# Expert weights scaled by a constant, the norm's factor moved to the rows, and one expert prepared ahead of the keys

## What was changed

GpSimd multiplies an expert's whole buffer by 64 in one operation. The factor of the norm goes onto the rows, in VectorE's scaling by the reciprocal root; for that its row is broadcast into the tile that held the bias of the values, by a DMA after the last use of that bias. The splits for the router no longer multiply by it. Expert 0 is loaded before the rows are quantised, and cut ahead of the keys of the first batch; each batch then cuts three. The two raw buffers change places.

```diff
-CUT_WITH = (3, 3, 3, 4)
+CUT_WITH = (3, 3, 3, 3)
...
         def raw_buffer(n):
-            return n % 2 if n < STORED else 1
+            return (n + 1) % 2 if n < STORED else 1
...
             sp.wait_ge(ffn0_added, CHUNKS)
             sp.dma_start(mask, a["mask"].rearrange("b (t p) l -> p b t l", p=P)).then_inc(xw_loaded, 16)
+            load_expert(sp, a, 0)
             sp.wait_ge(src_ready, 4)
-            for n in range(2):
-                load_expert(sp, a, n)
+            load_expert(sp, a, 1)
             for n in range(STORED):
                 sp.wait_ge(e_cut_ready, n + 1)
                 sp.dma_start(e_store[CUT_ORDER[n]], e_cut[n % 2]).then_inc(e_kept[n % 2], 16)
-                if n + 2 <= STORED:
+                if n + 2 < STORED:
                     load_expert(sp, a, n + 2)
+            load_expert(sp, a, STORED)
...
+            sp.wait_ge(xv_ready, TB * B)
+            sp.dma_start(bv[:, :], a["ff_ln_row"].partition_broadcast(P)).then_inc(const_loaded, 16)
             sp.wait_ge(proj, 12 * B)
...
             def scaled_weights(n, dst):
-                parts = dst.rearrange("p (k c) -> p k c", k=KB)
-                src = e_raw[raw_buffer(n)].rearrange("p (k c) -> p k c", k=KB)
-                for k in range(KB):
-                    nc.gpsimd.tensor_scalar(parts[:, k, 0:2 * D], src[:, k, 0:2 * D], ff_ln_w[:, k:k + 1], WS,
-                                            ALU.mult, ALU.mult)
-                return nc.gpsimd.tensor_scalar(parts[:, :, 2 * D:], src[:, :, 2 * D:], WS, 1.0, ALU.mult, ALU.mult)
+                return nc.gpsimd.tensor_scalar(dst, e_raw[raw_buffer(n)], WS, 1.0, ALU.mult, ALU.mult)
...
+            def cut_expert(n):
+                cut_hi(n)
+                cut_scaled(n)
+                cut_lo(n)
+
+            pool.wait_ge(src_ready, 4)
+            cut_expert(0)
             for b in range(B):
...
-                for n in range(sum(CUT_WITH[:b]), sum(CUT_WITH[:b + 1])):
-                    cut_hi(n)
-                    cut_scaled(n)
-                    cut_lo(n)
+                for n in range(1 + sum(CUT_WITH[:b]), 1 + sum(CUT_WITH[:b + 1])):
+                    cut_expert(n)
...
-            split_hi(4, ff_ln_w)
+            split_hi(4, None)
...
             def rms_scale(n):
                 vec.wait_ge(rstd_ready, n + 1)
+                vec.wait_ge(const_loaded, CONSTS + 16)
                 for t in range(T):
-                    last = nc.vector.tensor_scalar(work[:, t, :], xn[:, t, :], rstd2[:, t:t + 1], None, ALU.mult)
+                    last = nc.vector.scalar_tensor_tensor(work[:, t, :], xn[:, t, :], rstd2[:, t:t + 1], bv[:, :],
+                                                          ALU.mult, ALU.mult)
...
-            split_lo(4, ff_ln_w)
+            split_lo(4, None)
```

More of the change, by code:

```diff
@@ L160, in build @@
         ln_w = sb("ln_w", [P, KB], F32)
-        ff_ln_w = sb("ff_ln_w", [P, KB], F32)
         cos = sb("cos", [P, TB, HD], F32)
@@ L631, in _ @@
                          a["w_proj_t"].rearrange("(j p) d -> p j d", p=P)).then_inc(w0_loaded[2], 16)
-            consts = [(ones_col, "ones_col"), (neg_dup, "neg_dup"), (bq, "bq"), (bk, "bk"), (ln_w, "ln_w"), (ff_ln_w, "ff_ln_w")]
+            consts = [(ones_col, "ones_col"), (neg_dup, "neg_dup"), (bq, "bq"), (bk, "bk"), (ln_w, "ln_w")]
             for t, name in consts:
@@ L710, in _ @@
             sp.wait_ge(stored, 16 * B)
-        CONSTS = 12 * 16
+        CONSTS = 11 * 16
         @block.gpsimd
@@ L2308, in inputs_for @@
     c["ln_w"] = cols(f("L1_ffn_ln_w"))
-    c["ff_ln_w"] = cols(f("L1_ffn_ff_ln_w"))
+    c["ff_ln_row"] = f("L1_ffn_ff_ln_w")
     c["xwq"] = slots(f("L1_xattn_wq"))
```

## The program it belongs to

```python
def _rms(x, w):
    return x * jax.lax.rsqrt(jnp.mean(x * x, -1, keepdims=True) + EPS) * w
...
x = x + o @ wo
h = _rms(x, ff_ln_w)
logits = h @ wg
topv, topi = jax.lax.top_k(logits, TOP_K)
...
a = jax.nn.silu(jnp.einsum('bsd,edh->bseh', h, w1)) * jnp.einsum('bsd,edh->bseh', h, w3)
y = jnp.einsum('bseh,ehd->bsed', a, w2)
moe = jnp.einsum('bsed,bse->bsd', y, weights)
return x + moe
```

## Baseline

| what | value |
|---|---|
| time, median of 3 runs | 768.54 us (766.11 to 772.21) |
| the profiled execution: its time, its span | 766.18 us, 764.0 us |
| TensorE busy | 610.3 us (80%) |
| VectorE busy | 559.0 us (73%) |
| ScalarE busy | 444.2 us (58%) |
| GpSimd busy | 487.1 us (64%) |
| chain that ended last | TensorE 42%, VectorE 22%, GpSimd 14%, ScalarE 10%, issue 8%, DMA 3% |

### Profiler output for the unedited kernel

How to read it: one execution, slowest core, us unless ns; L and a number is a source line. 1 busy time by engine, 2 the same in 40 slices (tenths; PEclk the granted TensorE clock), 3 DMA queues, 4 the chain that set the end, 5 groups by cost and what they waited for, 6 DMA issues and landing times.

```text
span 764.0 us, 16417 instructions
## 1 busy us (share of the span) xinstructions
PE 610.3 (80%) x5410; PEld 423.2 (55%) x5410; DVE 559.0 (73%) x1888; ACT 444.2 (58%) x1224; POOL 487.1 (64%) x517
## 2 busy tenths in 40 slices
PE   0248997469788776789799889899998889999970
PEld 0014666246566554466477667677785446666640
DVE  5999758967877999877478758777875755555545
ACT  4923633049678652666556676686683537766640
POOL 1050755239989895398769859876743247777750
PEclk9867998699999999999899999999999999999995
DMA  9500130125555262023502342241251923333327
GB/s 305 207 1 1 39 127 1 56 82 167 166 165 165 84 202 89 1 54 59 96 18 56 59 81 43 42 78 22 57 180 30 401 60 101 108 108 107 104 89 275
DMA packets 80394, 78.04 MB, mean 102 GB/s; under 512 B 49280, under 2 KB 70528, under 8 KB 79680
## 3 DMA queue, kind: packets, MB, share of 16 engines
q1 hardware_dynamic: 74720, 62.30, 27.9%
q0 software_dynamic: 4512, 12.71, 5.7%
q10 hardware_dynamic: 1088, 2.10, 0.8%
HBM read 47.53 MB, written 18.55 MB: 86 GB/s over the span
## 4 chain that ended last, share of the span: by engine, by line
PE 42%; DVE 22%; POOL 14%; ACT 10%; issue 8%; DMA 3%; SPq 0%; ACTq 0%; DVEq 0%; POOLq 0%
PE ps L2251 8%; PE ps L1929 6%; PE ps L2274 4%; ACT arena L1102 4%; PE ps L2151 4%; POOL arena L867 3%; PE ps L2134 3%; PE ps L2167 3%; ACT arena L1010 3%; POOL arena L861 2%; PE ps L1894 2%; PE ps L1986 2%; POOL arena L802 1%; PE ps L2263 1%; PE ps L2226 1%
## 5 line engine op out<-in xcount | busy, mean ns | idle before, releaser
L867 POOL TENSOR_TENSOR arena<-arena,tiny 128x512 f32<-128x512 f32 x64 | 95.3, 1488 | 57.9 <-DVE tiny L1619 57.7
L1102 ACT ACTIVATE arena<-arena,tiny 128x128 f32<-128x128 f32 (+1 forms) x256 | 112.5, 443 | 0.5
L1607 DVE CUSTOM_DVE_ANT_0 arena<-ps,causal 128x128 f32<-128x128 f32 (+1 forms) x256 | 75.9, 353 | 14.7 <-issue 14.7
L2251 PE MATMUL ps<-arena 128*128 (+1 forms) x282 | 68.7, 380 | 0.7 <-issue 0.4
L1929 PE MATMUL ps<-arena,xt_hi 128*128 128x512 f16 x192 | 58.1, 384 | 8.8 <-ACT arena L1062 6.5
L902 POOL DMA_INDIRECT arena<-h_store,arena x47 | 45.8, 974 | 29.9 <-DVE arena L1746 15.8
L2151 PE MATMUL ps<-arena 128*64 128x128 f32 x768 | 56.1, 280 | 10.4 <-DVE arena L1623 5.7
L1615 DVE COPY arena<-ps 128x512 f32<-128x512 f32 x64 | 44.2, 691 | 26.8 <-PE ps L2134 24.2
L1760 DVE SCALAR_TENSOR_TENSOR ps<-ps,arena 128x256 f32<-128x256 f32 x47 | 20.3, 433 | 53.8 <-ACT arena L1166 53.8
L908 POOL DMA_INDIRECT y_store<-arena x47 | 46.4, 987 | 19.0 <-issue 11.6
L1010 ACT ACTIVATE arena<-arena 128x256 f32<-128x256 f32 x128 | 54.7, 509 | 2.7 <-DVE arena L1508 2.4
(11 more groups left out here) (313 smaller groups left out, 1729.6 us busy)
## 6 DMA issues: line engine op xcount, KB each, us to landing
e_store<-arena SPq DMA_DIRECT2D x13, 768.0 KB, 4.3
arena<-e_store SPq DMA_DIRECT2D x13, 768.0 KB, 9.1
work<-w_dram SPq DMA_DIRECT2D x27, 256.0 KB, 4.6
xn<-w_dram SPq DMA_DIRECT2D x21, 256.0 KB, 4.6
arena<-w_gate_up_t_dram SPq DMA_DIRECT2D x2, 1024.0 KB, 9.1
arena<-wq_dram SPq DMA_DIRECT2D x2, 1024.0 KB, 8.1
arena<-wo_dram SPq DMA_DIRECT2D x2, 1024.0 KB, 5.4
arena<-y_store SPq DMA_DIRECT2D x4, 512.0 KB, 8.9
```

What stands on the lines that cost most here:

```text
L867: nc.gpsimd.tensor_tensor(p, p, arec[:, u % 4, :].unsqueeze(2).broadcast_to([P, GH, L]), ALU.mult)\
L1102: nc.scalar.activation(p, p, ACT.Exp, bias=anm[:, u % 4, h:h + 1], scale=-1.0, accum_out=asum[:, u % 4, h:h + 1]).then_inc(a_exp, 1)
L1607: last = nc.vector.tensor_tensor_reduce(ap_[u % 4][:, h, 0:L], head_scores(u, h), causal[:, S - L:S], 1.0, 3.4e38, ALU.add, ALU.min, anm[: ...
L2251: last = mm(ps[:, 2 + i % 2, :], xg[:, i % 2, x_half * KB + k, :], weights(hidden_weights(slot, w_half, k), i), start=(n == 0), stop=(n == 5))
```

## A guess before measuring

Bound: a chain through ScalarE's exponentials, then VectorE's quantising of the output rows (about 256 to 300 us). Gains of 5.3, 1.5 and 0.2 us less a 0.5 us cost make 6.5 us less: 762.0 us, between 758.0 and 766.5.

## Measured

Run time went down by 1.0%.

| what | before | changed |
|---|---|---|
| first timing, median | 769.32 us (6 runs) | 761.66 us (6 runs), ratio 0.990 (0.9875 to 0.9926) |
| second timing, median | 767.99 us (16 runs) | 760.70 us (7 runs), ratio 0.9925 (0.9893 to 0.9957) |
| profiled execution, its span | 764.0 us | 758.9 us; in the second timing 757.5 us |
| VectorE busy | 559.0 us | 554.5 us |
| GpSimd busy | 487.1 us | 470.1 us |

By its medians the change makes the kernel about 7.5 us faster; the two ratios say 0.75 to 1.0%. Where it comes from is read by cutting the span at the same operations in each profile. The cuts are GpSimd's start on the keys' low halves of the last batch, its start on the root for the second chunk of the cross attention's rows, its start on the root of the last norm, and its index pattern (the IOTA row) that waits until the rows are scaled.

A forecast was written before the change was run, and what follows sets the result against it.

The forecast's parts named there:

- The main cause: Second attention's last batch and after: VectorE stays slow exactly until GpSimd's cuts end; these end about 280.4, not 291.4 us.
- that term, 5.3 us: Quantising the output rows: first chunk's roundings gain 1.1 us, two small operations 0.8, second chunk's scalings 1.6, its roundings 1.8.
- One expert ahead of the keys delays nothing: In GpSimd's 20.9 us wait before the keys at 164.81 us, one expert needs about 7 us after 154.3 us.
- The attention with 32 heads: Third attention: GpSimd's passes at four places lie on the chain, worth about 1.5 us of 1.9.
- The rows' scaling: VectorE's scaling of the rows with a second tensor operand costs some 0.5 us over its 2.19 us.
- The splits for the router: The splits, now without the factor, give 0.2 us back.
- The rival, loads that land late: Loads needed every 6.8 us land late, GpSimd still runs beside the quantising, slower row scaling is left: 769 us.

The follow-up runs named there:

- without the head start: Changed kernel with no expert cut ahead of the keys, three, three, three and four behind them: 767.14 us, ratio 0.9973; again 767.70 us, ratio 1.0001.

## Looking back

### Why the prediction was right

The forecast was 762.0 us; the two timings gave 761.66 and 760.70 us. Its direction, its main mechanism and the total came out; two terms were off in size and one link was missing.

**The main cause: VectorE runs free of GpSimd's cuts when it quantises the cross attention's output.** The forecast took it from the rates: a rounding or scaling of 128x256 f32 took VectorE 0.65 to 0.7 us while GpSimd was cutting experts, and 0.2 to 0.3 us while GpSimd was idle. The change ends the cuts at 281.6 us instead of 291.4 us, and the stretch from the last batch's keys to the root of the second chunk shrank from 47.30 to 42.20 us. With 10.1 us of GpSimd subtractions on unused memory put behind the last cut, with no DMA of their own, four roundings took 2.67 us and four scalings 2.59 us again, until the subtractions ended, and the kernel 767.16 us. That shows it. From the first chunk's reduction to the root of the second chunk it was 24.95 us before, 19.25 us with the change and 23.00 us with the subtractions added; the whole stretch took 47.36 us with them, but 1.4 us of that was TensorE at a lower granted clock ahead of them. The Trainium skill, page "SBUF — State Buffer", section "Who interferes with whom", says that VectorE's two-port modes and GpSimd share one pair of ports, which whoever starts first holds for its whole instruction. The traces agree: single roundings took up to 1.55 us beside a GpSimd operation of 1.50 us. The same section of the Trainium skill has reductions never contend on trn2. The maximum of the second chunk took 1.22 us beside the cuts before the change and 1.22 us with GpSimd idle after it, which agrees.

**The size of that term, 5.3 us, came out at 5.1 us.** By VectorE's rows alone more is gained: 2.75 to 1.25 us and 2.67 to 0.90 us for the roundings, 2.73 to 1.14 us for the second chunk's scalings, 1.20 to 0.34 us for two small operations, 5.7 us in all. The other 0.6 us is lost earlier, between the start of the keys on GpSimd and the first chunk's reduction: 22.35 us before, 22.94 to 22.96 us in the changed kernel and in each profiled variant without the head start or with the pass in three operations. VectorE's four operations on the queries' halves there took 2.91 us before, when GpSimd started on the keys 0.13 us behind them, and 3.22 us now, when GpSimd starts 0.17 us ahead of them; 0.31 us longer and 0.30 us of shift make up the 0.6 us. That the order of the two starts does it is argued, and no run tested it. So the closeness of 5.1 to 5.3 us is partly luck: 0.4 us more than forecast at the rows and 0.6 us lost ahead of them.

**One expert ahead of the keys delays nothing: right.** After it GpSimd was idle for 3.9 us until the first keys came, and these started 28.06 and 28.30 us after the statistics of their rows, 28.07 us before the change. The forecast didn't see how much hangs on this part, though. By VectorE's slow operations alone its worth is some 2 to 3 us, from two profiles without it; measured, the change without it took 767.70 us against 760.70 us with it, as long as the kernel before (767.99 us). In the profiles the stretch from the last batch's keys to the root of the second chunk accounts for 5.1 of these 7.0 us, and where the rest lies isn't shown. The link that the forecast lacked is TensorE's clock, with 2.0 of the 5.1 us. With a fourth expert in the last batch VectorE's first roundings took 3.78 us, TensorE stood idle for 2.98 us behind them and its granted clock fell to 0.50; its 16 products then took 3.60 us and not 1.92, and VectorE, by then fast, waited 2.08 us for TensorE. In the kernel before, the clock fell too (0.57 from 284 to 288 us), but VectorE was slow until 291.5 us, so it was hidden.

**The attention with 32 heads, 1.5 us forecast, gave 2.0 us.** It came from more than four places: from pass to pass in GpSimd's timeline, three of the six passes gave 0.5 us each, two 0.2 and 0.3 us and one nothing. About half of the 2.0 us comes from the merging and half from the constant: with three operations again, but with the constant, 0.9 us of it was lost.

**The rows' scaling, 0.5 us more forecast, cost 1.07 us: the term that was mis-sized.** It went from 2.19 to 3.26 us for eight, 350 to 477 ns for one, with GpSimd idle. The forecast allowed some 0.06 us more for each of the eight, without a row for it; it was 0.13 us. The Trainium skill, page "VectorE: DVE Perf Modes", section "Why `tensor_tensor` can't do 2×_2P or 4×", says of `tensor_tensor` that its second tensor takes the read port with which a one-tensor operation fetches two elements at a time. The scaling with a second tensor goes the same way, with 1.5 times the time. The splits for the router gave 0.25 us back (2.73 to 2.48 us), as forecast.

Together, with 0.16 us from the scaled rows to the end, the first profile has 5.1 + 2.0 - 1.05 + 0.16 us less behind the last keys, 6.2 us, and 6.5 us in all against the second. That this meets the forecast's 6.5 us is helped by luck, as the attention gave 0.5 us more and the scaling took 0.6 us more. The medians moved by 7.66 and 7.29 us; the last microsecond lies inside their intervals and isn't assigned to a stretch.

**The rival, loads that land late, showed only at its edge:** GpSimd waited 0.43 us once for an expert's load, and later 2.5 us for the next keys, so nothing hung on it.

### What to carry to other kernels

An engine that is off the chain can still set the rate of one on it: where VectorE's f32 operations from memory to memory take two to three times as long as elsewhere in the same profile, look at what GpSimd does in those microseconds, and move that work into a stretch in which GpSimd waits anyway. Price the move by the stretch that it frees, and then ask which engine ends that stretch next; here it was TensorE, and where GpSimd's cuts still held up the first chunk, its lower clock took 2.0 us of the freed time back. Few long GpSimd operations were cheaper here than many short ones (1.47 us a pass and not 1.83 us), but VectorE then waits longer for each.

### What the runs showed of the hardware that was not expected

- Beside GpSimd's subtractions of 0.65 us VectorE's roundings took 0.67 us each, beside merged passes of 1.50 us up to 1.55 us: about one VectorE operation got in for each GpSimd operation, whatever its own length (0.2 us). So merging GpSimd's operations made four roundings slower (3.78 us, before 2.75 us) where they still met.
- A factor read from a tile costs GpSimd more than a constant: 1.36 / 2 = 0.68 us for 128x512 against 1.21 / 2 = 0.60 us.
- An idle time of 3 us on TensorE, made by VectorE, was paid for twice: once as the wait, and again as 3.6 us for products that took 1.9 us, at a granted clock that had halved behind it. The idle time alone doesn't decide this. At one place in the last batch TensorE waited 1.95 us in two profiles, and the granted clock was 0.65 behind it in one and 1.00 in the other. Ahead of the second chunk, right behind filler products, waits of 2.37 us (before the change) and 2.08 us (once without the expert ahead of the keys) were followed by products at the full 1.92 us, while ahead of the first chunk a wait of 1.47 us was followed by 3.57 us. What decides it wasn't tested.
- Two profiles of one kernel, the one without the head start, at 763.27 and 767.41 us, differ by 3.0 us in this one stretch (44.35 and 47.35 us). In the first a wait of 0.66 us of GpSimd for a load let the four roundings through in 1.25 us, in the second they took 3.78 us: a small wait of one engine decided whether the other was held up.
